# A routed-expert and scan block: two pairs of token groups share one set of expert rows

## What was changed

Groups 2 and 3 of the first experts share one set of rows, and so do groups 0 and 1 of the second; the other groups keep sets of their own. In a shared set the first group's rows fill the full tiles of each expert first, and then one open tile per expert; the second group's rows go first into what is left of those open tiles, and then into tiles of their own. A shared set has 40 pairs where two sets had 48, so the total is 184 pairs. The first 8 pairs of a shared set can be computed when only its first group is placed, and the first group's results are gathered after 24 pairs; the second's wait for all 40. The placing on VectorE has more and smaller steps for it.

Moreover the phase and the scan no longer use XT as their scratch, and the normed rows of groups 1 to 3 (XN) go to the third buffer of XL, so that the next group can be turned into XT (T) while a scan runs; from the fourth routing on only two XL buffers take turns. The tables of waits for GpSimd's DMAs are gone. ORDER is a new one.

```diff
-ORDER = [("N", (0, 0), None), ("R", 0, 0), ("L", 0, 1), ("P", 0, 0, 0), ("P", 0, 1, 0), ("G", 0, 0, 0, 4),
...
+ORDER = [("P", 0, 0, 0), ("N", (0, 0), None), ("N", (0, 1), None), ("R", 0, 0), ("Q", 0, 0), ("L", 0, 1),
...
+         ("T", 0), ("K", 0, 3, 0), ("A0", 0), ("A", 0), ("W", 0, 3), ("P", 0, 1, 0), ("I", 0), ("H", 0),
+         ("P", 0, 2, 0), ("B0", 0, 3), ("A1", 0), ("J", 0), ("AP", 0), ("B", 0, 3, 0), ("E", 2, 0, 8), ("U", 0),
+         ("B", 0, 3, 1), ("A2", 0), ("C", 0, 1, 0, 3), ("C", 0, 1, 3, 4), ("S", 1), ("E", 2, 8, 24), ("N", None, 1),
+         ("A3", 0), ("T", 1), ("N", (1, 0), None), ("A0", 1), ("A", 1), ("I", 1), ("H", 1), ("C", 0, 2, 0, 3),
+         ("A1", 1), ("R", 1, 0), ("J", 1), ("AP", 1), ("Q", 1, 0), ("C", 0, 2, 3, 4), ("K", 1, 0, 0), ("U", 1),
+         ("A2", 1), ("E", 2, 24, 28), ("S", 2), ("E", 2, 28, 36), ("A3", 1), ("W", 1, 0), ("B0", 1, 0),
+         ("E", 2, 36, 40), ("N", (1, 1), None), ("N", None, 2), ("R", 1, 1), ("T", 2), ("Q", 1, 1), ("K", 1, 1, 0),
...
-PAIRS_BY = {
...
+SETS = (((0, 0, 0),), ((0, 1, 0),), ((0, 2, 0), (0, 3, 0)), ((1, 0, 0), (1, 1, 0)), ((1, 2, 0),), ((1, 3, 0),), ((1, 3, 1),))
+SET = {unit: (s, k) for s, units in enumerate(SETS) for k, unit in enumerate(units)}
+TILES = {(f, g, h): (T * 3 // 4, T // 4)[h] if (f, g) in HALVED else T for f, g, h in SET}
+PUT_IN = (0, 1, 2, 3, 2, 0, 1)
+SET_PAIRS = [sum(TILES[unit] for unit in units) + E // 2 for units in SETS]
+NP = max(SET_PAIRS)
+NT = 2 * NP
+TABLE_AT = [sum(SET_PAIRS[:s]) for s in range(len(SETS))]
+EARLY = 8
+FIRST_DONE = T + E // 2
...
+    def xl_of(rn):
+        return rn if rn < XBUF else (rn - XBUF) % (XBUF - 1)
...
+    def needed(s, hi):
+        return SETS[s][:1] if hi <= EARLY else SETS[s]
...
-        XN = kv[:].rearrange("p (l d) -> p l d", l=T)
+        XN = [kv[:].rearrange("p (l d) -> p l d", l=T)] + [XL[:, XBUF - 1, :, 0:D]] * (G - 1)
...
+                s, tiles = SET[f, g, half][0], TILES[f, g, half]
+                put = rows_in[PUT_IN[s]]
...
+                pool.wait_ge(zeroed[PUT_IN[s]], 16 * ZEROS[PUT_IN[s]])
+                if PUT_IN[s] in PUT_IN[:s]:
+                    last = s - 1 - PUT_IN[:s][::-1].index(PUT_IN[s])
+                    pool.wait_ge(eo_sb, pair_no[last, SET_PAIRS[last] - 1] + 1)
                 for i, part in enumerate(parts):
                     for j in part:
-                        keep_behind(("P", f, g, half), j - first)
...
-                rows = (2 * TILES[f, g, half] + E - 1) * P
+                s, k = SET[f, g, half]
+                done = FIRST_DONE if k == 0 and len(SETS[s]) > 1 else SET_PAIRS[s]
+                rows = (2 * done - 1) * P
                 for u in range(2):
-                    pool.wait_ge(eo_out[u], 16 * (pairs_by[f, g, half] // SLOTS))
+                    pool.wait_ge(eo_out[u], 16 * ((pair_no[s, done - 1] + 1) // SLOTS))
                 for j in range(lo * T // 4, hi * T // 4):
...
             def attention(n):
+                if n > 0:
+                    act.wait_ge(y_ready, n)
...
+                if pair:
+                    link(dve.scalar_tensor_tensor(out=past, in0=pos, scalar=1.0 / P, in1=upto.unsqueeze(1).broadcast_to([P, T, E]),
+                                                  op0=mult, op1=ALU.is_ge))
+                    link(dve.scalar_tensor_tensor(out=past, in0=past, scalar=float(P), in1=jump.unsqueeze(1).broadcast_to([P, T, E]),
+                                                  op0=mult, op1=mult))
...
+                elif k == 0:
+                    past_tiles(0, 0, 2 * EARLY, E, full)
+                    count_past(0, 2 * EARLY, E, tef[:, 0:2 * EARLY])
+                    tell(s, 0, EARLY)
+                else:
+                    a, b, c = 2 * EARLY, 2 * TILES[SETS[s][0]], 2 * SET_PAIRS[s]
+                    past_tiles(0, a, b, E, full)
+                    past_tiles(b - a, a, b + E, E, open_by)
+                    both = 2 * (b - a) + E
+                    last = tiles_past(0, both, E)[:, :, E - 1:E]
+                    link(dve.tensor_scalar(last, last, 1.0 - E, None, mult))
+                    count_past(0, both, E, tep[:, 0:both])
+                    link(dve.tensor_tensor(tef[:, a:b], tep[:, 0:b - a], tep[:, b - a:2 * (b - a)], add))
+                    past_tiles(0, b, c, E - 1, moved[:, 1, :])
+                    count_past(0, c - b, E - 1, tef[:, b:c])
+                    link(dve.tensor_tensor(tef[:, b:b + E], tef[:, b:b + E], tep[:, 2 * (b - a):both], add))
+                    tell(s, EARLY, SET_PAIRS[s])
...
+                link(dve.tensor_scalar(counted, total, 1.0 / P, None, mult))
+                dve.tensor_scalar(tiled[:, 0, :], counted, 127.0 / 256.0, ROUND, add, add)
+                link(dve.tensor_scalar(tiled[:, 1, :], counted, -127.0 / 256.0, ROUND, add, add))
+                link(dve.tensor_scalar(tiled[:], tiled[:], ROUND, None, sub))
+                dve.tensor_copy(held, tiled[:, 0, :])
+                dve.tensor_tensor_scan(full, onesf[:, 0:E], tiled[:, 1, :], 0.0, mult, add)
+                link(dve.tensor_tensor(tiled[:, 0, :], tiled[:, 0, :], tiled[:, 1, :], sub))
+                dve.tensor_tensor(moved[:, 0, :], full, tiled[:, 1, :], sub)
+                dve.tensor_tensor(counted, counted, tiled[:, 1, :], sub)
+                link(dve.tensor_tensor_scan(open_by, onesf[:, 0:E], tiled[:, 0, :], full[:, E - 1:E], mult, add))
+                link(dve.tensor_tensor(tiled[:, 0, :], open_by, tiled[:, 0, :], sub))
+                dve.tensor_tensor(base_b, counted, tiled[:, 0, :], add)
+                dve.tensor_tensor(counted, counted, tiled[:, 1, :], add)
+                dve.tensor_tensor(moved[:, 1, :], tiled[:, 0, :], full, sub)
+                return moved[:, 0, :], full, moved[:, 1, :]
+            def place_second(total):
+                link(dve.scalar_tensor_tensor(out=tiled[:, 0, :], in0=total, scalar=1.0 / P, in1=counted, op0=mult, op1=add))
+                link(dve.tensor_scalar(tiled[:, 0, :], tiled[:, 0, :], 127.0 / 256.0, ROUND, add, add))
+                link(dve.scalar_tensor_tensor(out=tiled[:, 0, :], in0=tiled[:, 0, :], scalar=ROUND, in1=held, op0=sub, op1=sub))
+                link(dve.tensor_tensor_scan(moved[:, 1, :], onesf[:, 0:E], tiled[:, 0, :], open_by[:, E - 1:E], mult, add))
+                link(dve.tensor_tensor(moved[:, 0, :], moved[:, 1, :], tiled[:, 0, :], sub))
+                link(dve.tensor_tensor(moved[:, 0, :], moved[:, 0, :], open_by, sub))
+                return base_b, open_by, moved[:, 0, :]
+            def tiles_past(at, n, experts):
+                return ranks[0:1, at * experts:(at + n) * experts].rearrange("p (t e) -> p t e", t=n)
+            def past_tiles(at, lo, hi, experts, by):
...
-                link(dve.tensor_scalar(XT[:], tmp[0], 1.0 / PI, ROUND, mult, add))
-                link(dve.tensor_scalar(XT[:], XT[:], ROUND, -PI, sub, mult))
-                dve.tensor_tensor(tmp[0], tmp[0], XT[:], add).then_inc(f_ready, 1)
+                link(dve.tensor_scalar(tmp[2], tmp[0], 1.0 / PI, ROUND, mult, add))
...
-                dve.scalar_tensor_tensor(out=XT[:], in0=ci[:], scalar=1.0, in1=kv[:], op0=sub, op1=mult)
                 link(dve.tensor_tensor(tmp[3], cr[:], kv[:], mult))
+                link(dve.scalar_tensor_tensor(out=kv[:], in0=ci[:], scalar=1.0, in1=kv[:], op0=sub, op1=mult))
...
```

More of the change, by code:

```diff
@@ L24 @@
 BG = B // G
-NT = 2 * T + E
-NP = NT // 2
 SLOTS = 4
@@ L30 @@
 LIFT = 1.0 / D
-ZEROS = 4
+ZEROS = (4, 4, 4, 4)
 EPS = 1e-5
@@ L36 @@
 ROUND = 12582912.0
-ORDER = [("N", (0, 0), None), ("R", 0, 0), ("L", 0, 1), ("P", 0, 0, 0), ("P", 0, 1, 0), ("G", 0, 0, 0, 4),
[26 rows of a table removed]
-HALVED = ((1, 3),)
-PAIRS_BY = {
[24 rows of a table removed]
-PRODUCTS_BY = {
[24 rows of a table removed]
-SLOT = {(f, g, 0): g for f in range(2) for g in range(G)}
-SLOT.update({(f, g, 1): (g + 1) % G for f, g in HALVED})
-TILES = {(f, g, h): (T * 3 // 4, T // 4)[h] if (f, g) in HALVED else T for f, g, h in SLOT}
+ORDER = [("P", 0, 0, 0), ("N", (0, 0), None), ("N", (0, 1), None), ("R", 0, 0), ("Q", 0, 0), ("L", 0, 1),
[25 rows of a table added]
+HALVED = ((1, 3),)
+SETS = (((0, 0, 0),), ((0, 1, 0),), ((0, 2, 0), (0, 3, 0)), ((1, 0, 0), (1, 1, 0)), ((1, 2, 0),), ((1, 3, 0),), ((1, 3, 1),))
[8 more added lines that the diff above has]
+FIRST_DONE = T + E // 2
 def build(nc, x, gamma, wq, wk, wv, wa, wg, wo, wr, br, w1, b1, w2, b2, out):
@@ L139, in build @@
     out_v = out.rearrange("(g b) (c l) d -> g (b c) l d", g=G, l=T)
-    rows_in = [nc.dram_tensor(f"rows_in{i}", (NT * P, D + 1), f32, kind="Internal").ap() for i in range(G)]
-    rows_out = [nc.dram_tensor(f"rows_out{i}", (NT * P, D), f32, kind="Internal").ap() for i in range(G)]
+    rows_in = [nc.dram_tensor(f"rows_in{i}", (2 * max(SET_PAIRS[s] for s in range(len(SETS)) if PUT_IN[s] == i) * P, D + 1), f32,
+                              kind="Internal").ap() for i in range(max(PUT_IN) + 1)]
```

(185 more changed lines are left out.)

35 lines of the change are left out of this document (15 added, 20 removed), and 92 rows, old and new, of tables (ORDER, PAIRS_BY, PRODUCTS_BY).

## What the kernel has to compute

```python
def ffn(x):                                   # E = 16 experts, H = 256, top 2
    probs = softmax(x @ Wr + br)
    w, idx = top_k(probs, 2);  w = w / sum(w)
    comb = zeros(T, E).at[arange(T)[:, None], idx].add(w)
    h = gelu(einsum('td,edh->teh', x, W1) + b1)
    o = einsum('teh,eho->teo', h, W2) + b2
    return x + einsum('teo,te->to', o, comb)

def attn(x):
    xn = rsqrt(sum(x * x) + EPS) * x * gamma * sqrt(128)
    q, k, v, g = xn @ wq, xn @ wk, xn @ wv, xn @ wg
    a = complex(*split(xn @ wa));  a = sigmoid(|a|) * exp(i * angle(a))
    y = associative_scan(a, k * v)            # y_t = a_t * y_(t-1) + k_t * v_t
    return (q * real(y) * silu(g)) @ wo

x = x + 0.5 * ffn(layernorm(x))
x = x + attn(layernorm(x))
x = x + 0.5 * ffn(layernorm(x))
```

## Baseline

| | |
|---|---|
| time, median of 3 runs | 995.12 us (988.52 to 995.16) |
| the profiled execution | 993.61 us, span 991.9 us |
| PE (TensorE matmul) busy | 715.9 us, 72% |
| PEld (weight load) busy | 597.3 us, 60% |
| DVE (VectorE) busy | 541.5 us, 55% |
| ACT (ScalarE) busy | 507.0 us, 51% |
| POOL (GpSimd) busy | 606.7 us, 61% |
| mean granted TensorE clock | 0.839 of full speed |
| DMA | 167.13 MB |
| the chain that ended last | PE 49%, issue 12%, DVE 12%, unknown queue 11%, ACT 10% |

### Its profile

One profiled execution on the slowest core, in us unless ns is written; L12 is line 12 of the kernel. 1 busy time (PEld: TensorE's weight loads), 2 busy tenths in 40 slices (PEclk: granted clock), 3 DMA queues, 4 the chain that ended last, 5 costly groups with the idle time before them and its releaser, 6 DMA issues.

```text
span 991.9 us, 15790 instructions
## 1 busy us (share of the span) xinstructions
PE 715.9 (72%) x4409; PEld 597.3 (60%) x4410; DVE 541.5 (55%) x1281; ACT 507.0 (51%) x1064; POOL 606.7 (61%) x551
## 2 busy tenths in 40 slices
PE   4434788787878768886867968785977639778871
PEld 4131688687348665386843868534966528767660
DVE  4945400304769958599954898566896247010201
ACT  1101255555777637777458674575673215544340
POOL 2471453355777775778857658577688536555554
PEclk9856699999978788987969678795998659999986
DMA  9890578777235562346731258231766507777863
GB/s 340 289 357 21 157 209 237 203 208 228 67 104 160 176 182 73 109 124 190 221 114 49 85 164 245 70 104 45 223 201 209 149 24 209 211 211 216 248 205 103
DMA packets 189278, 167.13 MB, mean 169 GB/s; under 512 B 19024, under 2 KB 176528, under 8 KB 188304
## 3 DMA queue, kind: packets, MB, share of 16 engines
q1 hardware_dynamic: 121168, 106.83, 35.9%
q0 software_dynamic: 16384, 33.72, 11.2%
q10 hardware_dynamic: 51648, 25.63, 8.8%
HBM read 104.57 MB, written 61.51 MB: 167 GB/s over the span
## 4 chain that ended last, share of the span: by engine, by line
PE 49%; issue 12%; DVE 12%; another core or an unknown queue 11%; ACT 10%; DMA 3%; SPq 1%; POOL 1%; ACTq 0%; POOLq 0%; DVEq 0%
PE bank L793 16%; PE bank L810 15%; PE bank L870 7%; PE bank L783 3%; PE bank L719 3%; ACT eo L546 2%; DMA WUP<-up_weights 2%; PE bank L765 1%; PE bank L709 1%; ACT kv L508 1%; DVE stats L922 1%; ACT hidT L538 1%; PE bank L882 1%; DVE XL L977 1%
## 5 line engine op out<-in xcount | busy, mean ns | idle before, releaser
L493 POOL DMA_INDIRECT got<-rows_out,IDX x256 | 285.3, 1114 | 181.1 <-ACT eo L546 77.4
L793 PE MATMUL bank<-xsT,WUP 128*128 128x128 f32 x1564 | 237.7, 300 | 57.0 <-ACT xsT L557 26.3
L810 PE MATMUL bank<-W,hidT 128*128 x1564 | 222.7, 288 | 45.1 <-ACT hidT L538 33.8
L793 PEld LDWEIGHTS bank<-xsT,WUP 128*128 128x128 f32 x1564 | 213.0, 211 | 69.9 <-issue 60.2
L472 POOL DMA_INDIRECT rows_in<-XL,IDX x128 | 166.7, 1302 | 120.0 <-DVE IDX L1037 53.5
L810 PEld LDWEIGHTS bank<-W,hidT 128*128 128x128 f32 x1564 | 202.9, 203 | 53.0 <-issue 51.8
L480 POOL DMA_INDIRECT rows_in<-XL,IDX x128 | 142.0, 1110 | 72.7 <-ACT eo L546 34.9
L538 ACT ACTIVATE hidT<-bank 128x512 f32<-128x512 f32 x200 | 118.2, 591 | 124.1 <-PE bank L793 71.0
L546 ACT ACTIVATE eo<-bank,xs 128x128 f32<-128x128 f32 x391 | 123.5, 369 | 107.8 <-PE bank L810 64.3
L870 PE MATMUL bank<-XT,WA 128*128 128x512 f32 x192 | 95.5, 659 | 19.2 <-DVE qg L1087 5.2
L557 ACT ACTIVATE xsT<-bank 128x256 f32<-128x256 f32 x200 | 74.2, 378 | 51.8 <-PE bank L783 30.4
(11 more groups left out here) (144 smaller groups left out, 852.4 us busy)
## 6 DMA issues: line engine op xcount, KB each, us to landing
WUP<-up_weights SPq DMA_DIRECT2D x400, 128.0 KB
xs<-rows_in SPq DMA_DIRECT2D x100, 258.0 KB
rows_out<-eo ACTq DMA_DIRECT2D x91, 256.0 KB
rows_in<-kv SPq DMA_DIRECT2D x16, 774.0 KB, 9.1
rows_in<-XL,IDX POOLq DMA_INDIRECT x256
got<-rows_out,IDX POOLq DMA_INDIRECT x256
out<-X SPq DMA_DIRECT2D x4, 1024.0 KB
X<-in_L_attn_x SPq DMA_DIRECT2D x3, 1024.0 KB, 11.9
```

What stands on the lines that cost most here:

```text
L493: pool.indirect_dma_start(got[:, k, j, :], None, rows_out[SLOT[f, g, half]][0:rows, :], bass.IndirectOffsetOnAxis(IDX[:, g, j, k:k + 1], 0 ...
L793: ins = pe.matmul(ps[2 + u % 2][:, k * P:(k + 1) * P], WUP[:, u, a, c * P:(c + 1) * P], xsT[:, u % 2, a * P:(a + 1) * P], start=True, stop ...
L810: ins = pe.matmul(o, hidT[:, v, (2 * a + c) * P:(2 * a + c + 1) * P], W2[:, ds(e * H + c * D, D)], start=(c == 0), stop=(c == 1))
```

## Expected

The prediction took TensorE to bound the kernel where the change acts. Its terms, -44 + 15 - 10 = -39 us, gave 956 us, 8 times in 10 between 930 and 984.

## Timing with the edit

Run time went up by 17.4%.

The changed kernel takes 1174.43 us (median of 10 runs, 1154.32 to 1212.44) where the kernel before takes 991.32 us in the same comparison (981.96 to 1000.13). The ratio is 1.1744, interval 1.166 to 1.1827: 17% slower. The profiled execution took 1176.94 us.

The account below looks back on a forecast made before the run.

Parts of the forecast that it names:

- 44 for 16 pairs that are no longer computed: Expert stretches: dropping 16 of 200 pairs, eight from each shared set, saves about 44 us elapsed at 2.8 us each.
- 15 for work that becomes waiting: Phases and scans: fewer pairs leave TensorE less to do, so 15 us of the saving becomes waiting.
- 10 for waits that the new order closes: TensorE's waits at expert stretch starts and near 750 us: turning during the scan and new order gain 10 us.
- the rival: Unheld gathers and late second groups of shared sets give about 1,010 us; slower by over 1% had chance 0.08.
- come in bursts against the weight loads: Rival's claim for gathers no longer held back; its sum has 15 us in the expert stretches.
- the late gathers of the shared sets: Rival's claim: second group, gathered only after all 40 pairs, starts attention late; 20 us more at each of two sets.
- the 43 of the prediction: TensorE's busy time on experts: 16 pairs at 2.7 us each removed, 43 us less.

## Afterwards

### Why the prediction was wrong

The prediction was 956 us, from 995.12 us (the median then known) less 44 for 16 pairs that are no longer computed, plus 15 for work that becomes waiting, less 10 for waits that the new order closes. The kernel takes 1174.43 us, 17% more than before.

**The main cause is that GpSimd's indirect DMAs are no longer held back.** The kernel before had waits, needed by no data, that kept each of them back until TensorE had got to a given point; the change dropped them. With nothing but these waits taken out of the kernel before, it takes 1173.08 us beside 992.61, a loss of 180 us and a ratio of 1.1814. The whole change has 1.1744. Without them GpSimd issues an indirect DMA every 1.26 us for as long as a scatter or gather lasts, 40 us for 32 of them, and when such a burst falls on expert work the other engines all but stop. In the changed kernel TensorE was busy 4.92 of 30 us from 165 to 195 us, and 36.91 of 40 right behind it, when GpSimd was idle; over the seven longest bursts outside attention it was busy 95 of 272 us. ScalarE moved a finished product out 21 us after TensorE had ended it. A burst of 12 over attention work, from 740 to 753 us, left TensorE busy for 10.32 of 13 us; whether that is for its length or for the work was not separated.

**The failed step is that the removal of the waits was put at nothing in the sum, and at 15 us in the rival, where it costs 180.** The prediction named it there, as gathers that "come in bursts against the weight loads", and with the late gathers of the shared sets it came to 1,010 us. It took the damage for contention between transfers. But the DMA engines had room (a DMA share of 0.24 and 67 to 74 GB/s in the bursts, against 0.82 and 231 GB/s outside), and what is slowed is the semaphore updates and the issue of instructions. That is why no busy time and no transfer length could price it. The trace of before had a hint of it: in the stretch from 750 to 800 us, in which TensorE was busy for only 27.71 us, GpSimd issued at the full pace of 1.26 us for 13 and again for 20 DMAs. The prediction read this stretch as waits that a better order would close. Whether the pace was the cause there was not tested.

**The pace is what counts, not the waits for TensorE's progress.** With two small waited memsets ahead of each indirect DMA, one every 1.54 us, the changed kernel takes 1010.68 us. With one, every 1.37 us, it takes 1120.15, and with none 1174.43. In the first of these TensorE was busy 28.05 of 30 us, nearly all of it expert work, in which GpSimd issued 19 DMAs. Waits on TensorE's pairs and products, put back in a coarse form, gave 1091.31 us: they set the mean pace, but let GpSimd issue at 1.26 us between them. The kernel before does that too, for 59% of its DMAs, but after the first 100 us never for more than 20 in a run, where the changed kernel has nine runs of 24 to 36; the length of a run was not varied by itself. What inside the chip holds the updates back was not found. Late loading of instructions was not tested as a rival; their two queues are busy for 0.2% and 0.1% of the span after the change, and for 0.3% and 0.1% before it. That the stall sets in between a step of 1.54 and 1.37 us is shown for these DMAs alone (128 rows of 516 or 512 bytes each).

The Trainium skill has a warning that bears on it, in "VectorE: DVE Perf Modes", section "The TRN2 errata — SBUF-src ops pay a fixed extra latency per instruction": semaphore increments of one engine at a high rate can deadlock another, and kernels in which several engines make them densely should space them. Nothing deadlocked here, and whether it is the same fault no run tells; that spacing the DMAs helps, the runs show (1174.43 to 1010.68 us).

**That 16 pairs less are less work was right.** With the same two memsets in both kernels, TensorE is busy for 726.9 us before and 672.9 us after the change, 54 us less, more than the 43 of the prediction.

**That this lies on the path was wrong.** The sum let 44 us of the removed work come off the path, took 15 back for new waiting and gained 10 from the order. With the same two memsets in the kernel before, in place of its waits, it takes 980.27 us beside 1010.68: at one pace of 1.54 us the rest of the change costs 30 us (38 by the ratios, since the two were measured in different comparisons) in place of a gain of 39. At 1.26 us it neither costs nor gains (1174.43 beside 1173.08). The pairs of a shared set (one set of rows for two groups of tokens) from the ninth on need the scatters of both its groups, and GpSimd brings these later than TensorE could use them. From the changed kernel with memsets, TensorE's timeline around the second shared set:

```profile
589.23 0.49 PE L726 MATMUL bank<-ident,ranks 128*128 128x128 f32 x2 [4.17 <-DVE ranks L1103]
629.06 1.08 PE L753 MATMUL bank<-ident,xs 128*128 128x128 f32 x4 [39.34 <-DMA xs<-rows_in]
```

TensorE stood 39.34 us until the second group's scatter, which ended at 624.4, let the next rows be loaded. In the kernel before, with the same memsets, a set of one group went from its first eight pairs to the next in 12 us. All of TensorE's waits for scattered rows together grew by 42 us; the two lines are of the change and of the kernel before, both with the memsets (busy us, mean ns, then idle before and what ended it):

```profile
L753 PE MATMUL bank<-ident,xs 128*128 128x128 f32 x361 | 75.9, 304 | 77.5 <-DMA xs<-rows_in 77.5
L780 PE MATMUL bank<-ident,xs 128*128 128x128 f32 x391 | 81.9, 301 | 35.5 <-DMA xs<-rows_in 35.5
```

In the chain that ended last GpSimd has 54% after the change and 40% before it, both with the memsets:

```profile
POOL 54%; issue 15%; PE 12%; DVE 8%; DMA 6%; ACT 3%; SPq 1%; another core or an unknown queue 0%; POOLq 0%; DVEq 0%
```

```profile
POOL 40%; PE 22%; issue 18%; DVE 12%; ACT 4%; DMA 3%; SPq 1%; another core or an unknown queue 0%; POOLq 0%; ACTq 0%; DVEq 0%
```

So the path runs for the most part through the 512 indirect DMAs, whose number the change leaves alone, and for 12% only through TensorE, from which it removes work. That the second scatter binds is supported by one more run. With GpSimd's gather of the first group put ahead of the scatter of the third, still with memsets, the first attention began 26 us earlier, but the rows of the first shared set's second group came 12 us later, TensorE's wait for them grew from 14.0 to 50.2 us, and the kernel took 1018.75 us. How the 30 to 38 us divide between the shared sets, the rest of the order, and the two buffers in place of three was not measured. The turning of the next group during the scan was not tried by itself either.

### What to carry to other kernels

Waits that no data needs may be there for the pace: before they are removed, read what the others do in a stretch in which the engine that they hold runs free, and take them out alone first. Where GpSimd issues many indirect DMAs beside other work, space them, a few tenths of a microsecond each, by something that doesn't depend on another engine; here this was a little better than the waits that it replaced in the kernel before (980.27 us beside 1001.31 in the same comparison, ratio 0.9823, interval 0.9724 to 0.9922). Padding that is removed by making two batches depend on each other is paid for when the engine that feeds both is on the path.

### What the runs showed of the hardware that was not expected

- Indirect DMAs of 128 rows, issued by GpSimd every 1.26 us beside expert work, all but stop TensorE, ScalarE and the load queue after the first few: 18 matmuls in 30 us, beside 217 in 30 us with one every 1.54 us.
- The DMA engines were mostly idle meanwhile (from 166 to 184 us the software queue took 16.0% of their time, the hardware queue 0.1%).
- ScalarE's waits for late updates, in the expert stages, came in pieces of up to 21.8 us at a step of 1.26 us, 12.4 us at 1.37, and 1.6 us at 1.54: a difference of 0.28 us a DMA decides over 164 us of the kernel. An update itself can be later than the wait is long: 21 us for a wait of 13.62.
